# GRU by sweeps: the update gate's kept preactivation in fp32, seeded into PSUM by ScalarE, with new emission orders

### What is the reference?

```python
gi = x @ W_ih + b_ih
gh = h @ W_hh + b_hh
i_r, i_z, i_n = jnp.split(gi, 3, axis=-1)
h_r, h_z, h_n = jnp.split(gh, 3, axis=-1)
r = sigmoid(i_r + h_r)
z = sigmoid(i_z + h_z)
n = tanh(i_n + r * h_n)
h = (1.0 - z) * n + z * h        # for each of 512 steps
out = x + all h
```

### What does the change do?

The update gate's kept preactivation is held as one fp32 value (`base_z`), which VectorE writes in MID where it wrote a slot before. In FINE and FINAL ScalarE copies it into the item's PSUM bank (`seed`), and TensorE adds the gate's four products onto it after a wait (`seeded`), without the two identity products. In MID the narrowing to fp16 and its remainder are of one gate instead of two. The wait of TensorE on the bank's last scan moves to the copy for these items. The lags of GpSimd, ScalarE and VectorE are new numbers. The hunks cut only add the semaphore `seeded`.

```diff
--- before.py
+++ after.py
@@ -114,8 +114,10 @@
 
         gi = sb("gi", [P, C, GATES, T])
 
-        base16 = wih_sb[:].bitcast(F16).rearrange("p c (m g t) -> p m c g t", m=2, g=GATES)
+        base16 = wih_sb[:, :, 0:2 * T].bitcast(F16).rearrange("p c (m g t) -> p m c g t", m=2, g=2)
         base_high, base_low = base16[:, 0], base16[:, 1]
+        base_z = wih_sb[:, :, 2 * T:3 * T]
+        KEPT = {GATE_R: 0, GATE_N: 1}
         h16 = [sb(f"h16_{i}", [P, C, T + 1], F16) for i in range(2)]
         d16 = [sb(f"d16_{i}", [P, C, T + 1], F16) for i in range(2)]
 
...
@@ -296,7 +298,7 @@
                     if kind(i) == MID:
                         c, s = chunk(i), seg(i)
                         pool.wait_ge(base_high_ready, i % ITEMS + 1)
-                        pool.tensor_tensor(base_low[:, c, 0:2, s], grz[:, i % SLOTS], base_high[:, c, 0:2, s],
+                        pool.tensor_tensor(base_low[:, c, 0, s], grz[:, i % SLOTS, GATE_R, :], base_high[:, c, 0, s],
                                            ALU.subtract).then_inc(base_low_ready, 1)
 
                 def addend(i):
@@ -329,8 +331,8 @@
                         pool.tensor_tensor(moved[:, m % 2, :], h_fin[:, chunk(i), cols], h_cur[:, chunk(i), cols],
                                            ALU.subtract).then_inc(moved_ready, 1)
 
-                for i, step in steps((2.1, 1.9, 2.5, 2.5), (4.05, 3, 3.6, 4.2), (1.65, 1.2, 2.15, 1.6),
-                                    (1.65, 3.65, 2, 1.75), (3.6, 3.7, 3.8, 3.7)):
+                for i, step in steps((2.2, 3.1, 2.5, 2.5), (4.05, 3.6, 3.6, 4.2), (1.65, 2.1, 3.3, 1.6),
+                                    (2.25, 3.2, 2, 1.75), (3.6, 3.7, 3.8, 3.7)):
                     (addend, change, narrowed, low_part, movement)[step](i)
 
             @block.scalar
@@ -378,9 +380,10 @@
                         act.wait_ge(grz_ready, i + 1 - (N_COARSE * ITEMS if kind(i) == MID else 0))
                         pre = gi[:, chunk(i), GATE_R, seg(i)] if kind(i) == INPUT else grz[:, i % SLOTS, GATE_R, :]
                         act.activation(rs[:, i % SLOTS, :], pre, ACT.Sigmoid).then_inc(r_ready, 1)
-                        kept, b_n = ((gi, bih_sb) if kind(i) == INPUT else (base_high, bhh_sb))
+                        kept, b_n = ((gi[:, chunk(i), GATE_N], bih_sb) if kind(i) == INPUT else
+                                     (base_high[:, chunk(i), 1], bhh_sb))
                         act.wait_ge(rn_done, i + 1)
-                        act.activation(kept[:, chunk(i), GATE_N, seg(i)], products_n(i), ACT.Identity,
+                        act.activation(kept[:, seg(i)], products_n(i), ACT.Identity,
                                        bias=b_n[:, GATE_N, chunk(i):chunk(i) + 1]).then_inc(base_n_ready, 1)
                     else:
                         act.wait_ge(rn_done, i + 1)
@@ -390,7 +393,7 @@
 
                     if kind(i) in (INPUT, MID):
                         act.wait_ge(grz_ready, i + 1 - (N_COARSE * ITEMS if kind(i) == MID else 0))
-                        pre = gi[:, chunk(i), GATE_Z, seg(i)] if kind(i) == INPUT else grz[:, i % SLOTS, GATE_Z, :]
+                        pre = gi[:, chunk(i), GATE_Z, seg(i)] if kind(i) == INPUT else base_z[:, chunk(i), seg(i)]
                     else:
                         act.wait_ge(z_done, i + 1)
                         pre = update(i)
@@ -399,8 +402,16 @@
                     act.activation(zc[:, i % SLOTS, :], pre, ACT.Sigmoid, scale=-1.0)
                     act.activation(update(i), pre, ACT.Sigmoid).then_inc(z_ready, 1)
                     if kind(i) == MID:
-                        act.activation(base_high[:, chunk(i), 0:2, seg(i)], grz[:, i % SLOTS], ACT.Copy
+                        act.activation(base_high[:, chunk(i), 0, seg(i)], grz[:, i % SLOTS, GATE_R, :], ACT.Copy
                                        ).then_inc(base_high_ready, 1)
+
+                def seed(i):
+
+                    if kind(i) in (FINE, FINAL):
+                        act.wait_ge(h_ready, i - Z_BANKS + 1)
+                        if SWEEPS[i // ITEMS - 1] == MID:
+                            act.wait_ge(grz_ready, i + 1 - (N_COARSE + 1) * ITEMS)
+                        act.copy(update(i), base_z[:, chunk(i), seg(i)]).then_inc(seeded, 1)
 
                 def tanh(i):
                     act.wait_ge(npre_ready, i + 1)
@@ -436,9 +447,9 @@
                     act.activation(whh_low_n[h // 2][:, h % 2, :], whh_diff[h % 2][:, GATE_N, :], ACT.Copy,
                                    scale=WEIGHTS_LOW).then_inc(whh_low_ready, 1)
 
-                for i, step in steps((1, 1.2, 1, 1.3), (1.6, 1.2, 1.4, 1.3), (2.2, 1.95, 1.95, 2.2),
-                                    (2.4, 2.15, 2.95, 2.9), (4.2, 4.3, 4.3, 3.85)):
-                    (reset_gate, update_gate, tanh, far, squared)[step](i)
+                for i, step in steps((1, 1.3, 1.2, 1.3), (1.6, 1.8, 1.75, 1.3), (2.2, 2.65, 1.95, 2.2),
+                                    (2.4, 1.85, 5.3, 2.9), (4.2, 4.55, 4.3, 3.85), (0, -0.45, -0.2, 0)):
+                    (reset_gate, update_gate, tanh, far, squared, seed)[step](i)
                     if step != 2:
                         continue
                     if 3 <= i < 3 + C:
@@ -563,7 +574,7 @@
                         dve.wait_ge(rn_done, i + 1)
                         dve.tensor_tensor(grz[:, i % SLOTS, GATE_R, :], products_r(i), gi[:, c, GATE_R, s], ALU.add)
                         dve.wait_ge(z_done, i + 1)
-                        dve.tensor_tensor(grz[:, i % SLOTS, GATE_Z, :], update(i), gi[:, c, GATE_Z, s], ALU.add
+                        dve.tensor_tensor(base_z[:, c, s], update(i), gi[:, c, GATE_Z, s], ALU.add
                                           ).then_inc(grz_ready, 1)
 
                 def reset_product(i):
@@ -584,8 +595,8 @@
                     else:
                         dve.tensor_tensor(products_n(i), products_n(i), r, ALU.mult).then_inc(rhn_ready, 1)
                     if kind(i) == MID:
-                        dve.scalar_tensor_tensor(out=base_low[:, c, GATE_N, s], in0=products_n(i), scalar=b_n,
-                                                 in1=base_high[:, c, GATE_N, s], op0=ALU.add, op1=ALU.subtract
+                        dve.scalar_tensor_tensor(out=base_low[:, c, 1, s], in0=products_n(i), scalar=b_n,
+                                                 in1=base_high[:, c, 1, s], op0=ALU.add, op1=ALU.subtract
                                                  ).then_inc(rest_ready, 1)
 
                 def argument(i):
@@ -643,8 +654,8 @@
                     dve.tensor_tensor(o_sb[:, n, :], x1[:, n, :], out_banks[n][:], ALU.add).then_inc(out_ready, 1)
 
                 last = TOTAL - 1
-                for i, step in steps((0.3, 0.9, 1.6, 1), (0.75, 1.65, 1.3, 1.3), (2.35, 3.15, 2.95, 2.3),
-                                    (1.25, 1.9, 1.8, 1.8), (2.87, 3.08, 2.73, 4.35), (5, 4.4, 5, 4.4)):
+                for i, step in steps((0.3, 1, 1.6, 1), (0.75, 1.45, 1.3, 1.3), (2.35, 3.15, 2.95, 2.3),
+                                    (1.25, 2.05, 1.45, 1.8), (2.87, 3.18, 2.73, 4.35), (5, 4.75, 5, 4.4)):
                     if i == last and step in (1, 2):
 
                         output(step - 1)
@@ -730,7 +741,7 @@
 
                         j = i - RN_BANKS
                         pe.wait_ge(n_ready, j + 1)
-                    if i >= Z_BANKS:
+                    if i >= Z_BANKS and kind(i) not in (FINE, FINAL):
 
                         pe.wait_ge(h_ready, i - Z_BANKS + 1)
                     if kind(i) in (INPUT, MID):
@@ -769,11 +780,12 @@
 
                             pe.wait_ge(base_low_ready, m + 1)
                             pe.wait_ge(rest_ready, m + 1)
-                        for g in (GATE_R, GATE_N, GATE_Z):
-                            pe.matmul(places[g], ident16[:], base_high[:, c, g, s], start=(g != GATE_N), stop=False,
+                        for g in (GATE_R, GATE_N):
+                            pe.matmul(places[g], ident16[:], base_high[:, c, KEPT[g], s], start=(g != GATE_N),
+                                      stop=False, skip_group_check=True)
+                            pe.matmul(places[g], ident16[:], base_low[:, c, KEPT[g], s], start=False, stop=False,
                                       skip_group_check=True)
-                            pe.matmul(places[g], ident16[:], base_low[:, c, g, s], start=False, stop=False,
-                                      skip_group_check=True)
+                        pe.wait_ge(seeded, i + 1 - ITEMS * (N_COARSE + 2))
                     for n, h in enumerate(in_order(i)):
                         if kind(i) == COARSE:
                             pe.wait_ge(h_ready, item_of(i, h) + 1)
```

(4 more changed lines are left out.)

### Where does the old version spend its time?

How to read it: one execution, slowest core, us unless ns; L and a number is a source line. 1 busy time by engine, 2 the same in 40 slices (tenths; PEclk the granted TensorE clock), 3 DMA queues, 4 the chain that set the end, 5 groups by cost and what they waited for, 6 DMA issues and landing times.

```text
span 267.9 us, 5487 instructions; the slowest of 8 cores (263.4 to 267.9 us)
## 1 busy us (share of the span) xinstructions
PE 245.3 (92%) x1889; PEld 206.6 (77%) x1889; DVE 196.2 (73%) x416; ACT 160.0 (60%) x460; POOL 122.6 (46%) x174
## 2 busy tenths in 40 slices
PE   8795969999999999999997999689999999999970
PEld 6534558888888888888885887468888888888860
DVE  0117495346676999999999789978777777777981
ACT  1022022464887877878877476666666666668940
POOL 1006100221323454454444257788767667677950
PEclk9679797999999999999999999979999999999995
DMA  7899950000000000000000000000000000000021
GB/s 197 184 263 300 342 207 6 0 0 0 4 0 0 0 2 2 4 2 0 0 2 1 2 1 2 0 0 2 2 2 0 4 0 2 0 4 0 2 89 74
DMA packets 4142, 11.44 MB, mean 43 GB/s; under 512 B 768, under 2 KB 768, under 8 KB 4112
## 3 DMA queue, kind: packets, MB, share of 16 engines
q1 hardware_dynamic: 3072, 9.96, 12.1%
q10 hardware_dynamic: 1040, 1.10, 1.8%
HBM read 10.01 MB, written 1.05 MB: 41 GB/s over the span
## 4 chain that ended last, share of the span: by engine, by line
PE 67%; DVE 11%; issue 4%; ACT 2%; DVEq 0%; POOL 0%; ACTq 0%; POOLq 0%
PE p_rn L783 24%; PE p_z L783 12%; PE p_rn L747 11%; PE p_z L747 5%; PE p_rn L773 3%; PE p_rn L775 3%; PE p_z L775 2%; PE p_z L773 2%; DVE h L620 1%; PE p_rn L765 1%; PE p_z L765 1%; ACT wih_sb L383 1%; DVE wo_sb L582 1%; DVE p_rn L598 1%; DVE y L566 1%
## 5 line engine op out<-in xcount | busy, mean ns | idle before, releaser
L307 POOL TENSOR_TENSOR add<-wo_sb,x_sb 128x256 f32<-128x256 f32 x96 | 69.7, 726 | 80.7 <-ACT x_sb L409 61.3
L783 PE MATMUL p_rn<-d,whh 128*128 128x256 f16 x320 | 55.9, 276 | 3.1 <-POOL d L317 3.1
L783 PE MATMUL p_rn<-h,whh 128*128 128x256 f16 x320 | 54.8, 273 | 0.0
L409 ACT ACTIVATE x_sb<-p_rn 128x256 f32<-128x256 f32 x96 | 36.6, 382 | 26.4 <-DVE p_rn L598 21.7
L783 PE MATMUL p_z<-d,whh 128*128 128x256 f16 x160 | 44.1, 276 | 0.0
L783 PE MATMUL p_z<-h,whh 128*128 128x256 f16 x160 | 43.6, 272 | 0.0
L387 ACT ACTIVATE wk_sb<-p_rn 128x256 f32<-128x256 f32 x80 | 30.6, 383 | 20.0 <-PE p_rn L783 19.6
L783 PEld LDWEIGHTS p_rn<-d,whh 128*128 128x128 f16 x320 | 31.3, 99 | 8.0 <-POOL d L317 3.8
L598 DVE TENSOR_TENSOR p_rn<-p_rn,gi 128x256 f32<-128x256 f32 x80 | 34.5, 431 | 2.5
L620 DVE TENSOR_TENSOR_SCAN h<-p_z,h,add 128x256 f16<-128x256 f32 x48 | 35.8, 746 | 0.1
L783 PEld LDWEIGHTS p_rn<-h,whh 128*128 128x128 f16 x320 | 31.0, 98 | 4.2 <-DVE h L620 0.3
(11 more groups left out here) (139 smaller groups left out, 425.4 us busy)
## 6 DMA issues: line engine op xcount, KB each, us to landing
wih_sb<-w_ih SPq DMA_DIRECT2D x4, 768.0 KB, 22.6
whh_sb<-w_hh SPq DMA_DIRECT2D x4, 768.0 KB, 27.9
wk_sb<-wkT SPq DMA_DIRECT2D x1, 1024.0 KB, 11.0
wo_sb<-woT SPq DMA_DIRECT2D x1, 1024.0 KB, 20.4
out<-xb SPq DMA_DIRECT2D x4, 256.0 KB, 2.1
x_sb<-x ACTq DMA_DIRECT2D x2, 256.0 KB, 4.5
x_sb<-x SPq DMA_DIRECT2D x2, 256.0 KB, 4.3
beta_b<-ln_b ACTq DMA_DIRECT2D x1, 256.0 KB, 13.4
```

The source lines that it names most:

```text
L307: pool.tensor_tensor(add[:, i % SLOTS, :], zc[:, i % SLOTS, :], nt[:, i % SLOTS, :], ALU.mult).then_inc(add_ready, 1)
L409: act.activation(nt[:, i % SLOTS, :], products_n(i), ACT.Tanh).then_inc(n_ready, 1)
L783: last = pe.matmul(places[g], whh16[:, h, columns(g)], states_of(i, h)[:, h, s], start=False, stop=(n == C - 1), skip_group_check=True)
```

### How fast was the old version?

| what | value |
|---|---|
| median of 3 runs | 271.07 us (269.70 to 271.11) |
| profiled execution, its own time | 269.56 us |
| its span, slowest core | 267.9 us (cores: 263.4 to 267.9) |
| TensorE products | 245.3 us busy, 92%, 1889 |
| VectorE | 196.2 us, 73%, 416 |
| ScalarE | 160.0 us, 60%, 460 |
| GpSimd | 122.6 us, 46%, 174 |
| fine products, line 783, d | 55.9 us (reset and new gates, 320) and 44.1 us (update gate, 160) |
| identity products, lines 773 and 775, reset and new gates | 20.0 us and 20.0 us, 80 each |
| ScalarE's tanh, line 409 | 36.6 us, 96 |

### What did the forecast say?

It took TensorE, never idle, to bound the fine sweeps, and VectorE and ScalarE waiting for each other to pace MID. 271 - 6.5 (fine sweeps) - 2.5 (MID) = 262 us, range 258.0 to 267.5.

### What happened to the run time?

The edit saved 3.6% of the run time.

The changed kernel took 260.94 us, the median of 4 runs (260.30 to 261.16), against 270.86 us for the kernel before in the same set (4 runs). The ratio is 0.9638, with a 95% interval of 0.9604 to 0.9672. The profiled execution took 261.16 us.

A forecast was written before the change was run, and what follows sets the result against it.

The forecast's parts named there:

- the first term: Fine sweeps: two of 18 products fewer in each of 40 FINE and FINAL items gives 7 us, taken as 6.5.
- the second: MID: new order and halved narrowing pieces give 0.3 us for each of 8 items, 2.5 us.
- ScalarE's copy goes into its gap ahead of the tanh: Fine sweeps: ScalarE idles 0.41 us before the tanh, so the added copy should not lengthen its chain.
- two products of 0.109 us are saved: FINE and FINAL: 0.22 us an item, at most 8.7 us, not all available because GpSimd's difference is needed three items later.
- The size of that gain: Fine items: the difference ends 0.35 us before its products; 0.35 / 2 = 0.175 us an item, 7 us over 40.
- the 8 FINAL items gain as the fine ones do: FINAL: counted with FINE among the 40 items, each saving about 0.175 us.
- MID gains 0.3 us an item: MID: next preactivations go ahead of this item's argument and narrowing pieces are halved; 8 items, 2.5 us.
- The loop of 3.47 us: MID: VectorE and ScalarE wait for each other in turn, 3.47 us an item, against 2.6 us of 24 products.
- The strongest way to slower: Fine sweeps: copy delays tanh 0.38 us, ScalarE's 1.63 us becomes about 2.02, over 1.96; 273 us; slower by over 0.5%: 0.06.

### Why the prediction came out near, and which of its steps missed

The forecast was 262.0 us by a sum of two gains, 6.5 us in the fine sweeps and 2.5 in MID; measured was 260.94. That the total was near is luck: the first term was about 2 us too large, the second, on cores whose clock kept its level, about 2 us too small.

The gain has two main causes of about equal size. In the fine sweeps TensorE bounds the kernel and has two products fewer in each item: the 32 FINE items took 59.23 us instead of 63.48. In MID the new order lets TensorE run through its products without a wait, where it had stood idle 0.95 us for the tanh ahead of the last item: on cores whose clock kept its level MID took 25.78 us instead of 30.67. With everything but the new orders the kernel already took 262.30 us against 270.41, a gain of 8.1; with the new orders and all products it took 265.98, a gain of 4.4; both together gave 9.9. They overlap in MID, where the first alone makes 2.9 of the 4.9 us and the orders alone make 4.7.

- That ScalarE's copy goes into its gap ahead of the tanh and doesn't lengthen its chain is right in FINE. Without the copy FINE took 59.2 us, as with it.
- That two products of 0.109 us are saved, but the difference that GpSimd makes of the states comes too late for all of it, is the right mechanism. With the subtraction left out, so that GpSimd only copies the states (0.40 us in place of 0.67), the waits went and the 32 FINE items took 56.4 us, 1.75 us an item, which is 16 products of 109 ns.
- The size of that gain, 0.35 us of slack divided by two, so 0.175 us for each of 40 items, 7 us in all and taken as 6.5, was mis-sized. In the steady part the period went from 1.970 to 1.828 us on average (8 items in 15.76 and in 14.63), 0.142 an item. The slack was read from the end of the difference to the start of the products that need it, and these start 0.05 to 0.06 us after that end even when they wait for it; so 0.30 us could be had, and half of it is 0.15. The step also takes all items alike. Only every second one needs a difference that is three items old, the others one of four: the periods alternate between 1.75 us, no wait, and 1.91, so that two of them together save 0.28 us, nearly that slack. For 32 FINE items 0.142 us makes 4.5 us; 4.25 were measured from tanh to tanh.
- That the 8 FINAL items gain as the fine ones do was part of the same term and is wrong: FINAL's gain was 0.26 us in place of 1.4. There GpSimd makes a second difference of each item (0.73 us) and ScalarE squares differences, for the test whether the states have settled. In a window of FINAL both engines are full or nearly so (fourth and fifth pair), before the change and after it:

```profile
248.00:252.00 4.00, 4.00 (x38) 3.44 (x36) 3.70 (x11) 3.89 (x15) 4.00 (x7) 1.00 0.00 0
```

```profile
240.00:244.00 4.00, 3.52 (x34) 2.90 (x32) 3.55 (x11) 4.00 (x16) 3.89 (x7) 1.00 0.00 0
```

After the change TensorE's weight loads wait there four times for GpSimd's difference, 1.6 us in all (from 231 to 245 us); before it was one wait of 0.2 us (239 to 253):

```profile
PEld p_rn L795 <- POOL d L319: 1.6, 4, 0.8
```

Without the copy FINAL took 14.31 us in place of 14.54, with GpSimd's shorter piece 14.14, and with the old orders 15.12. Which of the two engines makes the difference late was not isolated.
- That MID gains 0.3 us an item, 2.5 us, by the new order and the halved pieces is the right place and too small: 4.9 us on cores whose clock kept its level. The forecast had named TensorE's 2.6 us an item beside the 3.47 us of the loop between VectorE and ScalarE, but took only 0.3 of the 0.85 us between them. With the new orders alone the period was 2.62 us, all that TensorE's 24 products allow, and MID took 25.98 us.

The loop of 3.47 us was not VectorE and ScalarE alone, as that step had it. VectorE's addition that makes the tanh's argument was itself held up by GpSimd: 0.98 us while GpSimd made the fp16 remainder of an item (1.16 us). Halving that remainder alone in the kernel before, with the old orders and ScalarE's narrowing at full width, brought the addition to 0.50 us, the period to 2.98 and MID from 30.67 to 27.75. The new order does not need the halving: the addition then starts 0.21 us ahead of the remainder and takes 0.54 us, and it is the remainder, still of two gates, that grows, to 1.34 us. Putting the argument ahead of the next preactivations again in the changed kernel took MID from 25.78 to 27.94 us, with an addition of 0.56 us, little longer than alone; so most of those 2.2 us is the two engines' waiting for each other.

The blocking can be read from the rows. Both inputs of the addition in MID are in SBUF. Where no piece of GpSimd runs beside it, it takes 0.43 us; across the 1.16 us remainder it takes 0.98 and ends 0.28 us after it, across the halved one 0.50 and ends 0.29 us after it. In the fine sweeps, where one input is in PSUM, it takes 0.43 us even under GpSimd's difference (211.47 to 211.90 under 211.18 to 211.86 after the change). It goes the other way too: after the change VectorE starts 0.04 us ahead of the remainder, takes its 0.42 us, and GpSimd's piece is 0.90 us long in place of 0.67. The Trainium skill, "SBUF — State Buffer", sections "SBUF: two separate sides" and "Who interferes with whom", states this: an instruction of VectorE with two SBUF inputs contends with one of GpSimd that reads SBUF, and the one that starts first keeps the port for its whole length. The traces here agree, with the lengths of 0.98 and 0.90 us above, but for a small part: the addition ends 0.28 us after the remainder, sooner than the 0.43 us that it takes alone.

The strongest way to slower, that the copy delays the tanh by 0.38 us, did not come: the copy ended 0.13 us before the tanh began.

### What carries over to other kernels?

When a saturated engine loses work, read how late the next engine's result arrives now, count the hand-off as part of its time, and ask for which items the dependence really is that short; the saving goes only as far as that. When a loop between two engines is longer than its pieces, look for pieces that are longer there than the same shape elsewhere: a row that is twice as long can be a wait that no column of waits lists. When the loop is broken, the next engine's own work is the floor, so size the gain by it. Measure a change of work and its new order apart, since either can make the gain that the other is credited with.

### What did the runs show of the hardware?

The 1.16 us remainder on GpSimd more than doubled a VectorE addition that reads two SBUF tensors (0.43 to 0.98 us). In the chain of waits this time is no wait but 0.70 us of "issue" ahead of the next instruction (165.44 to 166.14 us in the kernel before).

TensorE's clock fell on some cores and not on others after the same pause. Ahead of MID TensorE waits 2.0 us for VectorE on every core, and on six of eight the clock fell behind it; the wait on core 0 of the changed kernel (core 7 shows the same 2.0):

```profile
PE p_rn L762 <- DVE x1T L640: 2.0, 1, 2.0
```

and then the 5 us behind it, on core 0 and on core 7 (the number after the fifth pair is the granted clock):

```profile
145.00:150.00 5.00, 5.00 (x34) 3.90 (x33) 2.21 (x6) 0.88 (x3) 0.59 (x1) 0.69 0.01 3
```

```profile
145.00:150.00 5.00, 5.00 (x48) 4.40 (x46) 3.90 (x10) 1.99 (x6) 0.21 (x1) 1.00 0.01 3
```

Core 0 has a granted clock of 0.69 over the stretch, so part of it at 1.2 GHz, and 34 products; core 7 stays at 2.4 GHz and has 48. The 14 products less are 1.5 us at 109 ns each, most of the 1.66 us between MID's two lengths after the change (27.44 and 25.78 us). What decides it on a core was not tried.
